# Four tiles' one-hots in one VectorE comparison of two broadcast bf16 operands, in a four-layer graph network

### Which function is being tuned?

```python
h = jnp.maximum(_layernorm(x, axis=-1), 0.0)
adj = jnp.zeros((n, n)).at[rows, cols].set(1.0)     # edges and the diagonal
deg = adj.sum(axis=1)
deg_inv_sqrt = jnp.where(deg > 0, jax.lax.rsqrt(jnp.maximum(deg, 1e-30)), 0.0)
norm = deg_inv_sqrt[:, None] * adj * deg_inv_sqrt[None, :]
x = x + norm @ (h @ W.T + b)
```

### What was edited?

All edge numbers are also cast to bf16 (`col16`). The one-hots of four tiles of one kind are made in one `tensor_tensor` comparison: its first operand is the row of node numbers, repeated for four tiles, its second the four tiles' node numbers, each repeated 256 times.

```diff
+        col16 = sb("col16", [P, 2, T], BF16)
...
             chain(cp(src_col[:], idx_raw[:, 0]))
             ts(src_neg, src_col[:], -1.0, None, ALU.mult).then_inc(sem("src_neg"), 1)
+            chain(cp(col16[:], idx_raw[:]))
             chain(cp(dst_col[:], idx_raw[:, 1]))
...
             def onehots0(i):
 
-                for t in range(i * G, (i + 1) * G):
-                    for dst, col, k in ((EN16[:, t], dst_col, t), (SN16[0][:, t], src_col, t),
-                                        (EN16[:, t + T // 2], dst_col, t + T // 2)):
-                        last = ts(dst, node_row16[:], col[:, k:k + 1], None, ALU.is_equal)
-                    if i == T // 2 // G - 1:
-                        last = ts(SN16[1][:, t], node_row16[:], src_col[:, t + T // 2:t + T // 2 + 1], None, ALU.is_equal)
+                def four(dst, end, t):
+
+                    return tt(dst[:, i * G:i * G + G], node_row16[:].unsqueeze(1).to_broadcast([P, G, N]),
+                              col16[:, end, t:t + G].unsqueeze(2).to_broadcast([P, G, N]), ALU.is_equal)
+                four(EN16, 1, i * G)
+                four(SN16[0], 0, i * G)
+                last = four(EN16[:, T // 2:T], 1, T // 2 + i * G)
+                if i == T // 2 // G - 1:
+                    last = four(SN16[1], 0, T // 2 + i * G)
                 last.then_inc(sem("l0_onehots"), 1)
```

### What did one profiled run look like?

The page is one execution under the profiler, slowest core; times in us unless marked ns, Lnnn a source line. Parts: engine busy times, 40 slices in busy tenths (PEclk is TensorE's granted clock), DMA queues, the critical chain, the costliest instruction groups (busy, mean ns, idle before and its releaser), DMA issues. The chain is left out here.

```text
span 951.7 us, 13733 instructions
## 1 busy us (share of the span) xinstructions
PE 902.1 (95%) x5068; PEld 716.2 (75%) x5068; DVE 659.3 (69%) x1400; ACT 459.0 (48%) x861; POOL 193.5 (20%) x146
## 2 busy tenths in 40 slices
PE   4899997999996999999998899999999999999997
PEld 3666786788875788888876488888888888888873
DVE  8889984887876999999996665555555555555335
ACT  6435333565555777778774143333333333333321
POOL 2000002444462466666760000000000000000000
PEclk9979998999999999999999899999999999999999
DMA  8114222000002434543430200000000000030000
GB/s 289 46 46 147 97 98 101 18 9 17 10 1 89 122 116 128 187 156 114 119 110 21 81 23 12 12 12 12 12 11 12 12 12 12 12 143 1 1 1 22
DMA packets 28139, 58.12 MB, mean 61 GB/s; under 512 B 4420, under 2 KB 5028, under 8 KB 26920
## 3 DMA queue, kind: packets, MB, share of 16 engines
q1 hardware_dynamic: 28072, 57.24, 18.2%
HBM read 39.91 MB, written 17.32 MB: 60 GB/s over the span
## 5 line engine op out<-in xcount | busy, mean ns | idle before, releaser
L825 PE MATMUL PS<-MSG,EN 128*128 128x512 f32 x512 | 203.4, 397 | 5.2 <-DVE MSG L1719 4.1
L826 PE MATMUL PS<-MSG,EN 128*128 128x512 f32 x512 | 200.4, 391 | 0.0
L825 PEld LDWEIGHTS PS<-MSG,EN 128*128 128x128 f32 x512 | 96.6, 189 | 33.1 <-DVE MSG L1719 8.9
L775 ACT ACTIVATE MSG<-U 128x512 fp32r<-128x512 f32 x64 | 40.5, 633 | 156.1 <-DVE U L1828 156.1
L826 PEld LDWEIGHTS PS<-MSG,EN 128*128 128x128 f32 x512 | 96.7, 189 | 19.6 <-issue 0.2
L1823 DVE TENSOR_TENSOR HT<-U,HT 128x512 fp32r<-128x512 f32 x64 | 44.3, 692 | 96.0 <-ACT U L778 96.0
L1823 DVE TENSOR_TENSOR MSG<-U,MSG 128x512 fp32r<-128x512 f32 x64 | 44.3, 693 | 82.9 <-ACT U L778 82.9
L1205 PE MATMUL PS<-W2S,HT 128*128 128x512 f32 x256 | 99.6, 389 | 0.0
L1206 PE MATMUL PS<-W2S,HT 128*128 128x512 f32 x256 | 99.6, 389 | 0.0
L1207 PE MATMUL PS<-W2S,HT 128*128 128x512 f32 x256 | 99.6, 389 | 0.0
L483 POOL TENSOR_SCALAR ST<-src_row,node_col 128x512 fp32r<-128x512 uint8 x32 | 52.5, 1653 | 200.1 <-PE PS L989 135.0
(11 more groups left out here) (317 smaller groups left out, 1822.3 us busy)
## 6 DMA issues: line engine op xcount, KB each, us to landing
WN<-l_filter_w SPq DMA_DIRECT2D x64, 256.0 KB, 2.7
l_filter_w<-WN SPq DMA_DIRECT2D x32, 256.0 KB, 2.0
l_filter_w<-HT SPq DMA_DIRECT2D x32, 256.0 KB, 2.0
L<-in_ea64T SPq DMA_DIRECT2D x32, 128.0 KB, 2.7
EA<-in_ea20T SPq DMA_DIRECT2D x16, 192.0 KB, 2.5
LW<-in_L_W1ab SPq DMA_DIRECT2D x1, 2048.0 KB, 8.1
WN<-in_L_W SPq DMA_DIRECT2D x2, 1024.0 KB, 5.3
LW<-in_L_W SPq DMA_DIRECT2D x1, 2048.0 KB, 9.3
```

Of the source, the lines that this page charges most:

```text
L775: act.activation(hi, x, ACT.Mish).then_inc(sem(f"l3{kind}_hi"), 1)
L825: pe.matmul(o, lhsT, hi, start=start, stop=False, skip_group_check=skip)
L826: return pe.matmul(o, lhsT, lo, start=False, stop=stop, skip_group_check=skip)
```

### How fast was the old version?

| | before |
|---|---|
| time, median of 3 runs | 952.15 us (951.34 to 952.59) |
| the profiled execution, its own time | 953.53 us |
| its span in the profile | 951.7 us |
| TensorE (PE) busy, share of the span | 902.1 us, 95% |
| VectorE (DVE) busy | 659.3 us, 69% |
| ScalarE (ACT) busy | 459.0 us, 48% |
| GpSimd (POOL) busy | 193.5 us, 20% |
| mean granted TensorE clock | 0.981 |

### What was predicted before the run?

First-layer edge counting was taken as bound by VectorE's one-hots: +3.9 us first half, +5.0 second, about 0.2 cast, less slack, so counting ends 6.0 us later; 952.2 + 6.0 gives about 958.2 us, range 955.0 to 961.0.

### Faster or slower?

The edit cost 0.64% of the run time.

| | before | after |
|---|---|---|
| time, median | 952.37 us (4 runs) | 959.0 us (958.02 to 959.19, 4 runs) |
| ratio to before | | 1.0064, 95% interval 1.0052 to 1.0076 |
| the profiled execution, its own time | 953.53 us | 958.99 us |
| its span | 951.7 us | 957.2 us |
| TensorE busy | 902.1 us | 903.6 us |

The kernel became slower by 6.6 us (952.37 of before is the median of the three runs above and a fourth). The timeline of the first layer in the kernel after shows it (start and duration in us, engine, line, operation, output<-inputs; in brackets the idle time before it and what ended it). It answers to the earlier trace rows.

A forecast was written before the change was run, and what follows sets the result against it.

The forecast's parts named there:

- VectorE would not pair the 16-bit elements, and a comparison would cost 1,247 ns: New one-hot comparison, second operand without neighbours to pair: 1247 ns less 0.08 us overlap, 1.17 us for four tiles against 0.84.
- The first half of VectorE's one-hots is on the path: First layer's edge counting: ScalarE's reduce stands behind VectorE's first 48 one-hots, which take 14.0 us for 10.1 (+3.9).
- The second half costs 5.0 us more and uses up its slack: VectorE's later one-hots, first layer: 15.2 us for 10.2; the last ends near 39.4, later than ScalarE's.
- The counting ends about 6.0 us later and all behind it shifts: First layer's counting on TensorE ends near 41.3 us, 6.0 later; VectorE's next step follows directly, giving about 958.2 us.
- TensorE's clock may move the time by some us: Stages behind the counting: TensorE's clock, and slack there, may change the forecast by some us.
- If pairs are formed after all, the time is about 949.3 us: Strongest opposite case: 12 operations of 0.60 us free ScalarE up to 3.1 us earlier, less 0.2 for the cast; faster 0.07.

### Why was the prediction right?

The forecast was 958.2 us, within 955.0 to 961.0; 959.0 was measured, after 952.37 for the kernel before. The change made the kernel slower because the second operand of the new comparison repeats one bf16 element 256 times in its innermost dimension. In that form VectorE took 1,228 ns for four tiles' one-hots of one kind, starting one every 1.13 us, where four single operations started 0.21 us apart, 0.84 us together. With that, the counting of the edges ended 5.89 us later, and all behind it shifted. With the same 25 comparisons, the node numbers stored twice so that the innermost dimension held two neighbours, one took 694 ns, and the kernel became faster than before: 950.15 us against 952.36 (ratio 0.9978, 0.9966 to 0.9989).

Point by point:

- *VectorE would not pair the 16-bit elements, and a comparison would cost 1,247 ns.* Measured: 1,228 ns, and a start every 1.13 us where 1.17 was forecast. No row of the trace before showed it for bf16; the price was taken from a subtraction of 1,024 32-bit elements, and it held but for that 0.04. The Trainium skill (Vector Engine (DVE) Microarchitecture Reference, 5.1 Performance modes) states that one element read 16 times by a two-source operation with 2-byte operands ran at one result in a cycle; the trace agrees, with 256 repeats and 1,228 ns.
- *The first half of VectorE's one-hots is on the path, because ScalarE waits for a sum behind it: 3.9 us and 0.2 for the cast of the node numbers.* Measured: that sum was ready 3.75 us later, since its twelve comparisons took 13.6 us and not 14.0, and ScalarE idled 6.62 us for it in place of 3.11. With the new comparisons in the first half alone, the step behind the counting started 4.08 us later and the kernel took 957.76 us (ratio 1.0045, 1.0028 to 1.0062).
- *The second half costs 5.0 us more and uses up its slack, so that in the end VectorE itself sets the time.* Measured: the last one-hot ended at 39.08 us, forecast 39.4, and TensorE waited 1.47 us for it. That this half cost just 5.0 us more was partly luck. Its thirteen comparisons took 15.2 us, as forecast, but not at 1.17 us a start: most started 1.13 us apart, and four took 5.03 us in place of 4.54 while GpSimd worked beside them, which the forecast did not have. With the new comparisons in this half alone, where GpSimd was done by then, the thirteen took 14.75 us. In that run only 1.94 us of VectorE's extra 4.9 reached the end of the counting, since that half had 3.0 us of slack, and the kernel took 954.32 us (ratio 1.0016, 1.0003 to 1.0029). With the whole change and the sum for ScalarE moved ahead of all comparisons, ScalarE was done 6.9 us earlier and the time did not come down: 960.15 us (ratio 1.0071, 1.0047 to 1.0096). There VectorE's last comparison ended at 39.90 us and TensorE waited 2.62 us for it; its last group then took 1.5 us longer at a lower clock, so that part of this time is not the change's own.
- *The counting ends about 6.0 us later and all behind it shifts.* Measured: 5.89 us later in the profile. From that step to the end of the span it was 916.1 us, and 916.4 before. The 6.6 us between the medians (the ratio of 1.0064 is 6.1 us, its interval of 1.0052 to 1.0076 is 5.0 to 7.2) agree with 5.89.
- *TensorE's clock may move the time by some us.* It did not in the change itself: the granted clock was lower in some stretches (0.85 in place of 1.00 from 20 to 30 us, 0.77 in place of 1.00 from 60 to 70) and higher in another (0.72 in place of 0.54 from 50 to 60), and the 916 us behind the counting stayed. (The work in these stretches lies some 6 us later than before, so they do not hold quite the same instructions.)
- *If pairs are formed after all, the time is about 949.3 us.* With the node numbers stored twice, which makes the pairs, the counting ended 2.40 us earlier, and the kernel took 950.15 us.

The delays of the two halves, 3.75 and 4.9 us, do not simply add up: 3.0 us of slack at VectorE's end come off once. Each half alone moved the end of the counting by 4.08 and 1.94, together 6.02, and the whole by 5.89.

### What carries over to other kernels?

A broadcast that repeats one 16-bit element in the innermost dimension took away the rate that the 16-bit type was chosen for; with the element stored twice, so that two neighbours were innermost, the same comparison took 694 ns in place of 1,228. Fewer, larger operations pay only if each keeps its rate: here four small ones at 0.21 us beat the one at 1.13 us, and lost to the one with pairs, which started every 0.60 us. And an engine with slack at its own end may still be on the path in the middle, where another engine waits for a small result in its queue.

### What did the runs show of the hardware that was not expected?

GpSimd's work beside the new comparisons became much slower, in the timeline of GpSimd of the kernel before and of the one after:

```profile
13.83 2.80 POOL L492 TENSOR_SCALAR W1sv<-W1sv 128x128 f32<-128x128 f32 x4 [10.46 <-DMA W2sv<-in_W2sv]
```

```profile
13.07 14.75 POOL L493 TENSOR_SCALAR W1sv<-W1sv 128x128 f32<-128x128 f32 x4 [9.70 <-DMA W2sv<-in_W2sv]
```

Four scalings of 128x128 took 14.75 us in place of 2.80. With the node numbers stored twice, and so pairs in the comparison, they took 6.92, with the unpaired comparisons in the first half only 12.01, and in the second half only, where they do not meet them, 2.76. But with VectorE's sum for ScalarE moved ahead of all comparisons, beside the same unpaired ones, they took 4.72. The Trainium skill (GPSIMD Engine Reference, 1. Specifications) states that GpSimd contends with VectorE's instructions that have two inputs in SBUF; the trace agrees, 14.75 against 2.80.

Most of it is one scaling. The four by themselves (shortest, median and longest in ns, first and last start in us), with the whole change and then with the sum ahead:

```profile
L493 POOL TENSOR_SCALAR W1sv<-W1sv x4: 1147/1288/10784, 13.1 to 26.7; 128x128 f32<-128x128 f32 x4
```

```profile
L493 POOL TENSOR_SCALAR W1sv<-W1sv x4: 1043/1140/1150, 13.7 to 17.3; 128x128 f32<-128x128 f32 x4
```

The first scaling began at 13.07, in the run of comparisons, and ended at 23.85, with VectorE's sum, which stands between the halves and has one input:

```profile
23.50 0.35 DVE L1404 TENSOR_REDUCE U<-U 128x64 f32<-128x192 f32 x1
...
24.90 1.31 DVE L1391 TENSOR_TENSOR TAB<-node_row,col 128x1024 bf16<-128x1024 bf16 x1
26.13 2.53 DVE L1391 TENSOR_TENSOR HT<-node_row,col 128x1024 bf16<-128x1024 bf16 x2
28.59 1.41 DVE L1391 TENSOR_TENSOR TAB<-node_row,col 128x1024 bf16<-128x1024 bf16 x1
29.93 2.35 DVE L1391 TENSOR_TENSOR HT<-node_row,col 128x1024 bf16<-128x1024 bf16 x2
```

With the first half alone it took 10.16 us and with pairs 4.56, and again it ended within 0.02 us of the end of that sum. With the sum ahead of the comparisons no scaling was held so long: each took 1.04 to 1.15 us. Why the later scalings got through beside the same comparisons and the first did not stays open.

VectorE became slower as well while GpSimd worked: its four comparisons from 24.90 to 29.93 took 5.03 us, where four of the first half took 4.54. In the kernel before, the scalings met the first half, where 18 single operations from 13.77 to 18.00 took 4.23 us, and 18 of the second half take about 3.53. No engine waited for the scalings, but these stretches of VectorE lie on the path, by about 0.7 us before and 0.5 after (both are estimates from these times).

In the counting, TensorE's clock clearly cost time only where the wait fell just ahead of the last group: with the sum moved ahead, TensorE idled 2.62 us, the granted clock from 39 to 42 us was 0.61 (partly at 1.2 GHz, partly at 2.4), and the last group took about 3.4 us in place of 1.9.
